# Attention and mixture of experts on one core: two expert units prepared inside attention, four row buffers, five staging slots

**Profiler page.** The page is one execution under the profiler, slowest core; times in us unless marked ns, Lnnn a source line. Parts: engine busy times, 40 slices in busy tenths (PEclk is TensorE's granted clock), DMA queues, the critical chain, the costliest instruction groups (busy, mean ns, idle before and its releaser), DMA issues.

```text
span 859.0 us, 22433 instructions
## 1 busy us (share of the span) xinstructions
PE 750.5 (87%) x7252; PEld 573.1 (67%) x7252; DVE 615.0 (72%) x2551; ACT 570.6 (66%) x1654; POOL 119.9 (14%) x116
## 2 busy tenths in 40 slices
PE   5799999999999999999999997477978977977934
PEld 3678788888888888888888885345554544543511
DVE  3598898899899899899889887354545645635512
ACT  2498899998989989999999886143533533532410
POOL 0101001000010010100100100545033124220000
PEclk9899999999999999999999999698989989978967
DMA  5576576675776766757756568000977878779689
GB/s 147 117 172 155 124 171 146 139 173 128 157 161 140 157 143 158 158 128 173 154 130 149 124 142 255 1 2 2 387 243 253 341 264 276 311 243 321 261 310 326
DMA packets 102197, 157.60 MB, mean 183 GB/s; under 512 B 12288, under 2 KB 65024, under 8 KB 101888
## 3 DMA queue, kind: packets, MB, share of 16 engines
q1 hardware_dynamic: 99968, 155.56, 66.0%
q10 hardware_dynamic: 2176, 1.31, 0.6%
HBM read 47.78 MB, written 41.94 MB: 104 GB/s over the span
## 4 chain that ended last, share of the span: by engine, by line
PE 70%; DVE 7%; DMA 6%; POOL 5%; issue 5%; SPq 4%; ACT 2%; ACTq 0%; POOLq 0%; DVEq 0%
PE bank L473 12%; PE bank L425 12%; PE bank L487 7%; PE bank L460 6%; PE bank L447 6%; PE bank L510 6%; POOL h L386 5%; PE bank L642 4%; PE bank L621 3%; PE bank L610 3%; SPq L292 3%; PE bank L573 3%; DMA XRlast<-scratch 2%; PE bank L586 2%; PE bank L418 2%
## 5 line engine op out<-in xcount | busy, mean ns | idle before, releaser
L789 ACT ACTIVATE Ps<-Ps,nmax 128x256 f32<-128x256 f32 x512 | 255.2, 503 | 24.5 <-DVE nmax L984 22.4
L984 DVE CUSTOM_DVE_ANT_0 Ps<-bank,masks 128x256 f32<-128x256 f32 x512 | 198.8, 421 | 24.7 <-issue 22.8
L473 PE MATMUL bank<-ident,Ps 128*128 128x128 f32 x1024 | 146.5, 276 | 1.9 <-ACT Ps L789 1.5
L473 PEld LDWEIGHTS bank<-ident,Ps 128*128 128x128 f32 x1024 | 116.4, 141 | 20.4 <-issue 12.8
L425 PE MATMUL bank<-hT,WT 128*128 128x256 f32 x512 | 125.6, 390 | 0.8 <-ACT hT L746 0.8
L460 PE MATMUL bank<-stack 128*128 128x256 f32 x512 | 117.3, 331 | 6.9 <-DMA stack<-parts 6.7
L425 PEld LDWEIGHTS bank<-hT,WT 128*128 128x128 f32 x512 | 95.6, 196 | 12.4 <-issue 1.1
L374 POOL TENSOR_TENSOR X<-X,bob 128x512 f32 (+1 forms) x32 | 40.8, 1277 | 446.6 <-ACT hn L754 419.8
L386 POOL TENSOR_SCALAR h<-X,mv,root 128x256 f32<-128x256 f32 x60 | 74.8, 1258 | 199.7 <-PE bank L610 143.2
L789 ACT ACTIVATION_READ_ACCUMULATOR Ps<-Ps,nmax 128x1 f32 x512 | 97.9, 191 | 0.0
L995 DVE COPY PTs<-bank 128x512 f32<-128x512 f32 x128 | 87.8, 686 | 5.3 <-PE bank L473 5.2
(11 more groups left out here) (80 smaller groups left out, 1066.4 us busy)
## 6 DMA issues: line engine op xcount, KB each, us to landing
stack<-parts SPq DMA_DIRECT2D x512, 128.0 KB, 2.4
scratch<-stage SPq DMA_DIRECT2D x64, 512.0 KB, 4.1
stage<-scratch SPq DMA_DIRECT2D x48, 512.0 KB, 6.5
X<-in_x SPq DMA_DIRECT2D x32, 256.0 KB, 2.8
out<-X SPq DMA_DIRECT2D x32, 256.0 KB, 5.7
XRlast<-scratch SPq DMA_DIRECT2D x4, 2048.0 KB, 16.4
f1s<-in_L_ffn_f SPq DMA_DIRECT2D x1, 2048.0 KB, 7.6
f2s<-in_L_ffn_f SPq DMA_DIRECT2D x1, 2048.0 KB, 13.0
```

The lines of the kernel that those rows point to most:

```text
L473: last = nc.tensor.transpose(PTb[h % 2][:, k * N + t * P:k * N + t * P + P], Ps[:, pr % 2, t, h % 2, k * P:k * P + P], ident[:, :])
L789: last = nc.scalar.activation(Ps[:, pr % 2, t, h, :], Ps[:, pr % 2, t, h, :], ACT.Exp, bias=nmax[:, pr % 2, t, h:h + 1], scale=-1.0, accum ...
L984: last = nc.vector.tensor_tensor_reduce(out=Ps[:, pr % 2, t, h, :], in0=s_bank(n)[:, h * N:h * N + N], in1=masks[:, t, :], scale=1.0, scal ...
```

**Timings so far.**

- median of 3 executions: 862.83 us (857.71 to 863.29)
- profiled execution, its time: 860.81 us
- its span: 859.0 us
- PE busy: 750.5 us (87%)
- VectorE busy: 615.0 us (72%)
- ScalarE busy: 570.6 us (66%)
- GpSimd busy: 119.9 us (14%)
- granted TensorE clock, mean: 0.944 of full speed
- a pair of scatters on PE in chunk 2 (L669, 16 matmuls): 1.07 us
- GB/s moved, slices 26 to 28 of 40 (each 21.5 us): 1, 2, 2
- GB/s moved, slices 29 to 40: 387, 243, 253, 341, 264, 276, 311, 243, 321, 261, 310, 326

**Reference program.**

```python
x = x + attention(layernorm(x), adj)        # x: 32 x 256 x 256, 8 heads of 32, mask by adj, softmax
x = x + experts(layernorm(x))

def experts(x):                              # 64 sets (16 experts x 4), F = 32
    grouped = x.reshape(B, S // 16, 16, D)
    logits = einsum('bgtd,des->bgtes', grouped, controller) + tie     # tie: linspace(0, 1e-6, 16) over t
    perm = (logits == max(logits, axis=t))                            # one token of 16 for each set
    inter = einsum('bgtesf,bgtes->bgesf', einsum('bgtd,desf->bgtesf', grouped, f1), perm)
    inter2 = einsum('bgesf,esfd->bgesd', relu(inter), f2)
    return einsum('bgesd,bgtes->bgtd', inter2, perm).reshape(B, S, D)
```

**Change tried.** Five `stage` slots instead of six and four `h2` buffers instead of three; `h2_3` and the five `permT` regions that are filled only later lie partly over attention's memory, the others behind it. The inverse root of the first 56 tiles' variance moves into batch B-3, GpSimd normalises units 0 to 2 during the last two batches, and transposes, logits and one-hot choice of units 0 and 1 are made in the last batch and just behind it, in banks `M`. The inverse root of the last eight tiles is spread over the units of chunk 0. In a unit the transposes for two units ahead come first, ahead of the first `select`, on TensorE and ScalarE, and the scatters are spread the same way in all units.

```diff
-    SLOTS = 6
+    SLOTS = 5
+    NORMS = 4
...
         XS = place("XS", [P, KT, ES, CG])
         stage = place("stage", [P, SLOTS, 4, D])
-        permT = place("permT", [P, REGIONS, UT * P])
-        permR = place("permR", [P, 2, UT * P])
+        h2, permT = [None] * NORMS, [None] * REGIONS
+        h2[3] = place("h2_3", [P, UT, D])
+        for r in (6, 2, 5, 4, 3):
+            permT[r] = place(f"permT{r}", [P, UT * P])
+        assert at[0] >= attention_end
+        for i in range(3):
+            h2[i] = place(f"h2_{i}", [P, UT, D])
+        for r in range(2):
+            permT[r] = place(f"permT{r}", [P, UT * P])
         h2T = place("h2T", [P, KT, UT * P])
         inner = h2T[:, :, :].rearrange("p k (b g) -> p (k b) g", g=CG)
-        h2 = place("h2", [P, 3, UT, D])
+        permR = place("permR", [P, 2, UT * P])
         LT = place("LT", [P, UT * P // 2])
...
-            return (n + REGIONS - AHEAD) % REGIONS
+            return n % REGIONS
...
+            sp.dma_start(ctl[:, :, :], controller.rearrange("(t p) e s -> p t (e s)", p=P)).then_inc(ctl_in, 16)
...
-                if n >= 3:
-                    pool.wait_ge(sel_ready, (n - 2) * UT)
+                if n >= NORMS:
+                    pool.wait_ge(sel_ready, (n - NORMS + 1) * UT)
+                if n == CHUNKS * UNITS - UNITS // 2:
+                    pool.wait_ge(late_root, 1)
                 for t in range(UT):
                     tile = n * UT + t
-                    last = nc.gpsimd.tensor_scalar(h2[:, n % 3, t, :], xtile(tile), mv2[:, tile, 0:1],
-                                                   root[:, 1, tile:tile + 1], ALU.subtract, ALU.mult)
+                    last = nc.gpsimd.tensor_scalar(h2[n % NORMS][:, t, :], xtile(tile), mv2[:, tile, 0:1],
+                                                   roots[:, 1, tile:tile + 1], ALU.subtract, ALU.mult)
                 last.then_inc(h2_done, 1)
-            norm_unit(1)
-            nc.gpsimd.memset(permT[:, 0:REGIONS - AHEAD, :], 0.0).then_inc(zeroed, 1)
-            for n in range(2, CHUNKS * UNITS):
+
+            def batch(b, par, last):
+                add_bo(b, par, last)
+                if isinstance(b, int) and b == B - 2:
+                    pool.wait_ge(early_root, 1)
+                    norm_unit(0)
+                    norm_unit(1)
+                if last:
+                    norm_unit(2)
+            batches(pool, batch)
+            pool.wait_ge(hT_ready, B)
+            clear(2)
+            pool.wait_ge(max_done, B * 8)
+            clear(3)
+            pool.wait_ge(bo_added, B)
+            clear(4)
+            pool.wait_ge(rbc_ready, B)
+            norm_unit(3)
+            pool.wait_ge(wo_ready, B)
+            clear(5)
+            pool.wait_ge(onorm_done, B)
+            clear(6)
+            for n in range(4, CHUNKS * UNITS):
                 norm_unit(n)
...
+                if last:
+                    unit_transpose(0, (M[0], M[1]))
...
                 scores(b, par, 2)
+                if last:
+                    pe.wait_ge(ctl_in, 16)
+                    logits(0, M[0])
                 scores(b, par, 3)
...
+                if last:
+                    one_hot_transpose(0, M[0])
...
+                if last:
+                    pe.wait_ge(perm_saved, 1)
+                    pe.wait_ge(res_done, b)
+                    unit_transpose(1, (M[0], M[1]))
                 pv(b, par, 0)
...
             p_transpose(B - 1, 6)
             p_transpose(B - 1, 7)
+            logits(1, M[0])
             pv(B - 1, 1, 1)
             r_transpose(B - 1, True)
             o_project(B - 1)
...
+            pe.wait_ge(onorm_done, B)
+            pe.wait_ge(perm_done, AHEAD)
...
                 pairs = scatters(u) if c > 0 else ()
-                if len(pairs) == 2:
-                    scatter(c - 1, pairs[0])
+                if ahead:
+                    unit_transpose(n + AHEAD)
                 select(n, 0)
                 if n + 1 < CHUNKS * UNITS:
                     one_hot_transpose(n + 1)
-                if len(pairs) == 3:
-                    if ahead:
-                        unit_transpose(n + AHEAD)
+                if pairs:
                     scatter(c - 1, pairs[0])
-                    select(n, 1)
-                    if ahead:
-                        logits(n + AHEAD)
-                    select(n, 2)
+                select(n, 1)
+                if ahead:
+                    logits(n + AHEAD)
+                select(n, 2)
+                if pairs:
                     scatter(c - 1, pairs[1])
-                    select(n, 3)
+                select(n, 3)
+                if len(pairs) > 2:
                     scatter(c - 1, pairs[2])
-                else:
-                    select(n, 1)
-                    if ahead:
-                        unit_transpose(n + AHEAD)
-                    if len(pairs) == 2:
-                        scatter(c - 1, pairs[1])
-                    select(n, 2)
-                    if ahead:
-                        logits(n + AHEAD)
-                    select(n, 3)
...
                 pe.wait_ge(sel_act, (c + 1) * CT)
+                if c == 0:
+                    pe.wait_ge(ffn_in, 16 * 2)
...
+                if last:
+                    save_h2T(0, (M[0], M[1]))
...
+                if last:
+                    save_one_hot(0, M[0])
...
+                if last:
+                    save_h2T(1, (M[0], M[1]))
...
+            def roots_step(i, tiles, done):
+
+                chain_wait()
+                ins = root_step(i, mv2[:, tiles, 1], roots[:, :, tiles])
+                if i == ROOT_STEPS - 1:
+                    ins.then_inc(done, 1)
+                else:
+                    mark(ins)
 
...
+                    elif isinstance(b, int) and b == B - 3 and i < ROOT_STEPS:
+                        roots_step(i, slice(0, (B - 4) * QT), early_root)
...
+                if last:
+                    tied_logits(0, M[0])
...
+                if last:
+                    group_maximum()
...
+                if last:
+                    one_hot(0)
...
             save_pt(B - 1, 6)
+            tied_logits(1, M[0])
+            group_maximum()
             normalise(B - 1)
+            one_hot(1)
             residual(B - 1)
             sums_of_result(B - 1)
             mean_variance(mvr, QT)
             keep_statistics(B - 1)
             mark(nc.vector.memset(rsum[:, :, :], 0.0))
-            chain_wait()
...
+            def late_root_steps(c, u, t):
+                if c == 0 and u * UT + t < ROOT_STEPS:
+                    roots_step(u * UT + t, slice((B - 4) * QT, TILES), late_root)
...
-                three = len(pairs) == 3
                 save_selected(c, u, 0)
+                late_root_steps(c, u, 0)
                 if pairs:
                     finish(c - 1, pairs[0])
                 save_selected(c, u, 1)
-                if three:
-                    if ahead:
-                        tied_logits(n + AHEAD)
-                    save_selected(c, u, 2)
-                else:
-                    if pairs:
-                        finish(c - 1, pairs[1])
-                    save_selected(c, u, 2)
-                    if ahead:
-                        tied_logits(n + AHEAD)
-                if three:
+                late_root_steps(c, u, 1)
+                if ahead:
+                    tied_logits(n + AHEAD)
+                save_selected(c, u, 2)
+                late_root_steps(c, u, 2)
+                if pairs:
                     finish(c - 1, pairs[1])
+                if ahead:
+                    group_maximum()
                 save_selected(c, u, 3)
+                late_root_steps(c, u, 3)
                 if ahead:
                     one_hot(n + AHEAD)
-                if three:
+                if len(pairs) > 2:
                     finish(c - 1, pairs[2])
```

More of the change, by code:

```diff
@@ L85, in gnn_moe_kernel @@
         mv2 = sb("mv2", [P, TILES, 2])
-        root = sb("root", [P, 4, TILES])
+        root = sb("root", [P, 4, 2 * QT])
+        roots = sb("roots", [P, 4, TILES])
         gmax = sb("gmax", [P, UT * GPT // 2])
@@ L153, in gnn_moe_kernel @@
         adj_in, b_in = sem("adj_in"), sem("b_in")
-        ffn_in = sem("ffn_in")
+        ffn_in, ctl_in = sem("ffn_in"), sem("ctl_in")
+        early_root, late_root = sem("early_root"), sem("late_root")
         x_in = [sem("x_in0"), sem("x_in1")]
@@ L362, in _ @@
                                     pattern=[[-1, P]], channel_multiplier=1).then_inc(consts, 1)
-            nc.gpsimd.memset(permT[:, REGIONS - AHEAD:REGIONS, :], 0.0).then_inc(zeroed, 1)
+            for r in range(2):
+                nc.gpsimd.memset(permT[r][:, :], 0.0).then_inc(zeroed, 1)
             values = np.linspace(0.0, 1e-6, T).astype(np.float32)
@@ L374, in add_bo, with clear @@
                 nc.gpsimd.tensor_tensor(xb, xb, bob[:, :, :], ALU.add).then_inc(bo_added, 1)
[L375 to L378 removed]
+            def clear(r):
```

(115 more changed lines are left out.)

7 lines of the change are left out of this document (1 added, 6 removed).

**Forecast.** The prediction took serial preparation behind attention, waits for GpSimd's rows and, in later chunks, TensorE and slots as bounds: 16.8 + 10.5 + 10.5 - 1.5 = 36.3 us, from 862.83 to about 827 us, between 814 and 843.

**Effect.** Run time went down by 5.2%.

The changed kernel took 816.67 us (median of 4, 815.23 to 818.25) against 861.86 us for the kernel before (median of 4, 857.71 to 863.29): ratio 0.9484, 95% interval 0.9445 to 0.9522. That is 45 us, where 36 were forecast. The profiled execution has a span of 814.4 us (859.0 before).

The account below looks back on a forecast made before the run.

Parts of the forecast that it names:

- The serial chain behind attention: Between last residual and first select: 19.3 us of preparation moves almost wholly into the last two batches; first select 16.8 us earlier.
- The two allowances inside this term: At the end of attention: 1.5 us for work added to a busy last batch, 1 us for transposes before the first select.
- Chunk 0: Units of chunk 0: a fourth buffer gives GpSimd a whole unit for rows; 38.1 us becomes 27.6, 10.5 less.
- a unit of 7.3 us with its rows ready: A chunk 2 unit before the change, not waiting for GpSimd's rows; the forecast put units at 6.9 us.
- Chunks 1 to 3: Units of the later chunks: 43.6 us falls to 40 as GpSimd waits go; about 3.5 us each, 10.5 us together.
- a floor of 36 us for TensorE: Units of chunks 1 to 3: TensorE would need 36 us, from 27.6 and eight pairs of scatters at 1.07.
- the loss of a slot: Chunks 1 to 3: five slots leave three tiles ahead of a pair's scatter instead of four, so 40 us instead of 36.
- a limit that comes close: Chunks 1 to 3: 16 gathers of 512 KB and 2.1 MB of stores; a gather takes 7.6 us on the chain.
- Expert stages: Expert stages wait for the fifth slot's write; 1.5 us taken off the gain.
- The prediction's way to a slower kernel: Later gathers make chunks 1 to 3 50 us each, expert stages wait 6 us: 879 us; slower by over 1%, chance 0.03.

**Why the time came out inside the range but 10 us below the forecast.**

The main cause of the 45 us is a shorter unit in all four chunks: the units took 170.5 us before and 140.8 us after, 29.7 of the 44.6 us between the two spans. It takes the fourth row buffer and the new order in the unit together. With the fourth buffer but the old order the kernel took 835.4 us (0.972 of the kernel before), with the new order but three buffers in use 865.2 us (1.008), with both 816.7 us (0.948), all three with the early preparation. That preparation of the first two units, which was moved into attention, gave another 16.5 us: put back behind it alone, the kernel took 831.5 us (0.968) and the units kept their lengths. The expert stages and the end lost 1.6 us.

Point by point:

- **The serial chain behind attention, forecast 16.8 us: right.** The first select moved from 559.77 to 543.23 us, 16.5 us earlier. The two allowances inside this term were near the mark too. For 1.5 us in the fuller last batch, the last residual began 1.95 us later (in the six profiled executions that had the preparation inside attention at 541.6 to 544.9 us, against 540.5 in the two without it). For 1 us of transposes ahead of the first select, that select stands 0.76 us behind the start of the last residual, and 0.1 us ahead of it in the two runs that had the transposes further back in the unit: 0.9 us.
- **Chunk 0, forecast 10.5 us from the fourth buffer: size right (11.0 us), a part of it from the order.** The prediction took a unit of 7.3 us with its rows ready as the mark and gave 0.4 us a unit to the order. The mark held: with four buffers and the transposes, logits and addition of the tie back in their old places, which in chunk 0 is the old order but for one root step, a unit took 7.30 us (the first 8.8) and the four 30.5, 7.7 less than before. The new order brings a unit to 6.7 us and the four to 27.2. With the whole old order the four took 33.0: there a root step of 0.40 us that the change had put into chunk 0 stands in front of a select's copy (1.40 us of wait, 0.97 without it there, 0.81 with the change), and one stretch of 3.1 us ran at a granted clock of 0.51.
- **Chunks 1 to 3, forecast 10.5 us: the step that failed.** They gave 18.7 us (6.8, 6.7 and 5.3). The units took 37.9 us in the mean where 40 were forecast, and 44.1 before where the 43.6 of chunk 2 alone were put in (1.6 of the 8.2 us missed). The 40 were built from a floor of 36 us for TensorE and 4 us for the loss of a slot. The floor was too high: with half of each gather left out, the units took 31.4, 31.1 and 29.5 us. The 36 us added eight scatters of 1.07 us in full to units of 27.6 us; but units without scatters contain waits for copies of selects (TensorE was busy 20.75 of the 27.15 us of chunk 0), and scatters fill them: with half gathers chunk 1 had TensorE busy 28.55 of 31.41 us, 7.8 us of added work for 4.3 us of added time. The 4 us for the slot were not there: with six slots instead of five (only half of `f2` loaded to make room) the ratio was 0.9477 (0.9416 to 0.9538) against 0.9484 (0.9445 to 0.9522), the units of the three chunks took 112.4 us instead of 113.7, and a gather took 8.0 us instead of 6.8. What sets the pace is what the gathers and stores move: 299 GB/s with the transfer engines busy 0.89 of chunk 1's units, and 335 GB/s at 1.01 from 606.81 to 628.90 us. The prediction named these transfers as a limit that comes close, but no rate stands in its sum; it took the 7.6 us of one gather on the chain of waits as a latency that a slot has to cover. By an estimate from these rows it was mostly time behind other transfers: at 299 GB/s 512 KB take 1.8 us. By the Trainium skill, page "DMA: Bandwidth & Descriptors", section "Queues, rings and completion order", each transfer engine takes its descriptors in ring order. The trace agrees: with a slot more, gathers are issued sooner and stand longer, 8.0 us instead of 6.8, at 298 and 299 GB/s. That 40 lay only 2 us above the measured 37.9 is luck: a floor 5 us too high and a slot's 4 us that were not there stood in for a rate that the sum did not have.
- **Expert stages, forecast 1.5 us lost to the fifth slot: too much.** The three stages up to the next select are 0.5 us longer together, and not for the slot: they took 23.1 us each with five and with six slots, and 22.9 as before in the two runs with five slots and the transposes back in their old places. The prediction's way to a slower kernel, units of 50 us in a chunk and 6 us of waits in each expert stage, did not come. The last expert stage and the closing took 1.1 us more; why is not shown.

Sum of the misses: 8.2 us too little in chunks 1 to 3, 1.0 too much allowed for the experts, 0.5 in chunk 0, less 1.1 at the end and 0.3 at the start. That is 8.3 us, which is the difference between the 36.3 us of the sum and the 44.6 us of the spans. The rest of the 10 us is the start of the forecast, 862.83 us where the kernel before took 861.86 in this comparison, and rounding and the difference between spans and times.

What stays open: the old order costs 19.1 us in the units, and moving back only the transposes, their copies, the logits and the addition of the tie cost 5.4 of them (30.5, 38.7, 39.3 and 37.9 us; ratio 0.9585), 3.3 in chunk 0 and 2.1 in the others. Of the other 13.7 us, 2.5 lie in chunk 0, with the root step and the slow stretch named above. How the 11.2 in chunks 1 to 3 divide between VectorE's split of addition and maximum and the scatters' places was not tried, nor whether the lower clock there (0.88, 0.88 and 0.86 against 1.00, 1.00 and 0.95) is a cause of its own.

**What to carry to other kernels.**

A buffer more and an order that issues the next unit's work first are one change: the buffer gives the time, the order spends it, and here the buffer without the order brought about a third of the gain in the units (10.6 of 29.7 us; 13.1 without the 2.5 us that a root step in front of a copy and one slow stretch cost in chunk 0), the order without the buffer a loss (19.4 us). Here a stage had waits for copies, and 7.8 us of added matmuls lengthened it by 4.3, so a floor is better measured by taking the suspected limit away than by adding durations. A slot on the chain of waits is not the limit where the transfers behind it leave no bandwidth: the busy share of the transfer engines (0.89 here) and one run with a slot more told that. And an experiment that puts an order back has to be read stage by stage: here the same edit meant another order in units without scatters than in units with them.

**What the runs showed of the hardware.**

A wait can cost TensorE more than its length. In chunk 2 of the kernel before, TensorE's timeline shows the matmuls behind a wait for GpSimd:

```profile
699.08 1.97 PE L573 MATMUL bank<-ident,h 128*128 128x128 f32 x8 [2.76 <-POOL h L386]
700.98 1.94 PE L669 MATMUL bank<-stage,permT 128*32 128x256 f32 x16
702.85 1.24 PE L610 MATMUL bank<-permR,h 32*128 32x128 f32 x16
```

and in the changed kernel the same work in the same chunk:

```profile
659.38 1.09 PE L548 MATMUL bank<-ident,h 128*128 128x128 f32 x8
660.40 0.73 PE L652 MATMUL bank<-permR,h 32*128 32x128 f32 x16
...
665.51 1.07 PE L711 MATMUL bank<-stage,permT 128*32 128x256 f32 x16
```

The three groups took 5.15 us before and 2.89 us after: the granted clock was 0.50 from 699.08 to 704.09 us, the lower level (1.2 GHz), and 1.00 in the second fence's stretch, the higher (2.4 GHz). Behind a wait of 2.76 us another 2.3 us were lost. Not every wait does this. In chunk 0 of the kernel before, two units on end had the same wait, and only the second was followed by slow transposes:

```profile
572.33 1.09 PE L573 MATMUL bank<-ident,h 128*128 128x128 f32 x8 [1.90 <-POOL h L386]
...
581.58 1.94 PE L573 MATMUL bank<-ident,h 128*128 128x128 f32 x8 [1.90 <-POOL h L386]
```

And with four buffers and the old order a stretch of chunk 0 ran at 0.51 with no wait for rows in front of it. In the units of the four chunks the granted clock was 0.89, 0.88, 0.92 and 0.77 before and 1.00, 1.00, 0.95 and 0.87 after, and TensorE's busy time for the same matmuls fell from 126.0 to 110.6 us. This is an account of busy time, not a test of its own, and some of it lay under waits for gathers. The Trainium skill, page "TensorE: Matmul & The Clock Gate", section "Part 1: The HAM clock gate", says that "the default state is throttled, and activity releases the throttle"; the trace agrees where slow groups stand right behind a wait (1.97 us behind 2.76), while 1.09 us behind the first wait of 1.90 shows one that did not bring the lower clock.
